# The last sequence's bonus takes a PSUM bank behind the first half's four pairs of chunks, and the order of all engines is made anew

### What does this kernel compute?

```python
xa = _ln(x, ln1_w, ln1_b)
sx = jnp.concatenate([state[:, 1:2] - xa[:, :1], xa[:, :-1] - xa[:, 1:]], axis=1)
xxx = jnp.tanh((xa + sx * maa_x) @ maa_w1).reshape(b, l, 5, DM)
xxx = jnp.einsum('blfd,fde->blfe', xxx, maa_w2)
xm = xa[:, :, None] + sx[:, :, None] * (maa_stack + xxx)
...
w = jnp.exp(-jnp.exp(time_decay + jnp.tanh(xw @ td_w1) @ td_w2)).reshape(b, l, h, s_)
r = (xr @ Wr.T).reshape(b, l, h, s_)
k = (xk @ Wk.T).reshape(b, l, h, s_)
v = (xv @ Wv.T).reshape(b, l, h, s_)
g = jax.nn.silu(xg @ Wg.T)
def step(s, rkvw):
    r_t, k_t, v_t, w_t = rkvw
    a = k_t[..., :, None] * v_t[..., None, :]
    out = jnp.einsum('bhi,bhij->bhj', r_t, u * a + s)
    s = a + w_t[..., :, None] * s
    return (s, out)
...
og = ((og - m) / jnp.sqrt(va + 1e-05)).reshape(b, l, e) * gn_w + gn_b
x1 = x + og * g @ Wo.T
xc = _ln(x1, ln2_w, ln2_b)
sx2 = jnp.concatenate([state[:, 0:1] - xc[:, :1], xc[:, :-1] - xc[:, 1:]], axis=1)
xk2 = xc + sx2 * ffn_maa_k
xr2 = xc + sx2 * ffn_maa_r
rr = jax.nn.sigmoid(xr2 @ Wfr.T)
kk = jnp.square(jax.nn.relu(xk2 @ Wfk.T))
return x1 + rr * (kk @ Wfv.T)
```

### What was edited?

The first half's pairs of the last sequence take slots 0, 1, 2, 3 in place of 0, 1, 3, 4, and the bonus takes slot 4 in place of 2; the waits of `spread_last`, `bonus_sum` and `gather_last` follow the new owners of the banks. The lists of calls of GpSimd, ScalarE, VectorE and TensorE are put in another order over the whole program, and the places and counts of the filler matmuls change. The diff is cut to the banks, the waits, the ends of the lists of ScalarE and TensorE, and VectorE's list from sequence 2's last chunks on; the lists ahead of these are reordered in the same manner.

```diff
@@ -161,9 +161,9 @@
             return pv[:, (10 * b + slot) % 3]
 
         def pair_bank(u, h):
-            return value_bank(LAST, 6 + u if h else u if u < 2 else u + 1)
-
-        bonus_bank_last, gather_bank_last = value_bank(LAST, 2), (value_bank(LAST, 5), value_bank(LAST, 10))
+            return value_bank(LAST, 6 + u if h else u)
+
+        bonus_bank_last, gather_bank_last = value_bank(LAST, 4), (value_bank(LAST, 5), value_bank(LAST, 10))
 
         def pair_cols(u, h):
...
@@ -768,10 +768,10 @@
             squares_last(1)
             head_std_last(1)
             token_std_last(0)
+            norm2_last(0)
             token_std_last(1)
-            norm2_last(0)
+            load_table(ACT.Tanh)
             norm2_last(1)
-            load_table(ACT.Tanh)
             relu_last(0)
             relu_square_last(0)
             receptance_tanh_last(0)
...
@@ -1066,151 +1066,151 @@
...
-            mix(3, V)
+            scan(2, 6)
+            scan(2, 7)
             mix(3, W)
-            scan(2, 6)
             residual(1)
             moments(1)
-            kv(2, 7)
-            mix(3, K)
-            scan(2, 7)
-            finish(0)
-            mix(3, R)
             bonus_out(2)
             wkv_out(2)
+            mix(3, V)
+            mix(3, K)
+            mix(3, R)
+            finish(0)
+            head_rstd(2)
+            normalise_heads(2)
             shift2(1)
+            mix2_k(1)
+            mix2_r(1)
+            kv_last(0, 0)
+            kv_last(1, 0)
             mix_g(3)
-            mix2_k(1)
-            head_rstd(2)
-            mix2_r(1)
-            normalise_heads(2)
-            kv_last(0, 0)
+            residual(2)
+            kv_last(2, 0)
+            moments(2)
             scan_last(0, 0)
-            kv_last(1, 0)
             scan_last(1, 0)
-            kv_last(2, 0)
             scan_last(2, 0)
-            residual(2)
             kv_last(3, 0)
-            moments(2)
             scan_last(3, 0)
+            finish(1)
+            bonus_out(3)
             kv_last(0, 1)
-            finish(1)
             carry_in(0)
-            bonus_out(3)
             scan_last(0, 1)
-            kv_last(1, 1)
             wkv_last(0)
             shift2(2)
-            carry_in(1)
             mix2_k(2)
             mix2_r(2)
+            kv_last(1, 1)
+            kv_last(2, 1)
+            carry_in(1)
+            kv_last(3, 1)
             scan_last(1, 1)
-            kv_last(2, 1)
-            kv_last(3, 1)
             carry_in(2)
             carry_in(3)
             scan_last(2, 1)
             scan_last(3, 1)
             gate(3)
+            head_rstd_last(0)
             wkv_last(1)
-            head_rstd_last(0)
             normalise_heads_last(0)
             gate_last(0)
             head_rstd_last(1)
+            residual_last(0)
             normalise_heads_last(1)
+            moments_last(0)
             gate_last(1)
-            residual_last(0)
-            moments_last(0)
-            residual_last(1)
             rstd_last(0)
             normalise2_last(0)
+            finish(2)
+            residual_last(1)
             moments_last(1)
-            finish(2)
+            shift2_last(0)
             rstd_last(1)
             normalise2_last(1)
...
@@ -1420,10 +1420,14 @@
                         pe.wait_ge(scan_done, CHUNKS * LAST)
                     elif u == 1:
                         pe.wait_ge(vr_ready, LAST)
+                    elif u == 2:
+                        pe.wait_ge(o_ready, LAST)
                     else:
-                        pe.wait_ge(scan_done, CHUNKS * LAST + 2 * unit(u - 2, 0))
-                elif u < 2:
-                    pe.wait_ge(scan_done, CHUNKS * LAST + 2 * unit(u + 2, 0))
+                        pe.wait_ge(scan_done, CHUNKS * LAST + 2 * unit(0, 0))
+                elif u == 0:
+                    pe.wait_ge(scan_done, CHUNKS * LAST + 2 * unit(3, 0))
+                elif u == 1:
+                    pe.wait_ge(vr_ready, B)
                 elif u == 2:
                     pe.wait_ge(o_ready, LAST + 1)
                 else:
@@ -1441,7 +1445,7 @@
                     pe.wait_ge(bonus_ready, HALVES)
                 pe.wait_ge(rk_ready, b + 1)
                 if b == LAST:
-                    pe.wait_ge(o_ready, LAST)
+                    pe.wait_ge(scan_done, CHUNKS * LAST + 2 * unit(1, 0))
                 else:
                     pe.wait_ge(scan_done, CHUNKS * b + 6)
                 bank = bonus_bank_last if b == LAST else value_bank(b, 8)
@@ -1467,7 +1471,7 @@
                     keep_clock(keep, pair_bank(2, 1))
                 pe.wait_ge(p_ready, CHUNKS * LAST + unit(2 * a + 1, h))
                 if a == 0 and h == 0:
-                    pe.wait_ge(vr_ready, B)
+                    pe.wait_ge(scan_done, CHUNKS * LAST + 2 * unit(2, 0))
                 elif a == 0:
                     pe.wait_ge(scan_done, CHUNKS * LAST + 2 * unit(1, 1))
                 for g in range(G):
@@ -1475,6 +1479,11 @@
                                           rec_last[:, h, G * a + g].rearrange("p q t -> p (q t)"), start=(a == 0),
                                           stop=(a == HALVES - 1))
                 mm.then_inc(gather_done, 1)
+
+            def idle_last(count):
+
+                pe.wait_ge(x1_ready, LAST)
+                keep_clock(count, pc[:, 0])
 
             def var_last(h):
...
             spread_last(0, 0)
+            spread_last(1, 0)
+            spread_last(2, 0)
             lora_out_g(3)
-            var_(2)
-            spread_last(1, 0)
-            project_k(3)
-            unblock_rstd(2)
+            out_product(2)
+            ffn_k(1)
             project_r(3)
-            ffn_k(1)
-            spread_last(2, 0)
-            out_product(2)
+            ffn_r(1)
             spread_last(3, 0)
-            ffn_r(1)
-            spread_last(0, 1)
             ffn_v(1)
             bonus_sum(3)
+            spread_last(0, 1)
             tr2(2)
-            spread_last(1, 1)
             gather_last(0, 0)
             gather_last(0, 1)
             project_g(3)
+            spread_last(1, 1)
             spread_last(2, 1)
             spread_last(3, 1)
             ffn_k(2)
             ffn_r(2)
             var_last(0)
             gather_last(1, 0)
-            gather_last(1, 1, keep=2)
+            idle_last(1)
+            gather_last(1, 1)
             keep_clock(3, pv[:, 0])
             var_last(1)
-            keep_clock(2, pv[:, 0])
             out_product_last(0)
-            keep_clock(1, pv[:, 0])
+            ffn_v(2)
             out_product_last(1)
-            ffn_v(2)
             tr2_last(0)
-            keep_clock(2, pv[:, 0])
+            keep_clock(3, pv[:, 0])
             tr2_last(1)
             ffn_k_last(0)
             ffn_r_last(0)

```

More of the change, by code:

```diff
@@ L359, in _ @@
             scale_w1()
+            rstd_1(1, 2)
             mixed(0, W)
-            rstd_1(1, 2)
+            mixed(0, R)
             mixed(0, K)
-            mixed(0, R)
             mixed(0, GT)
+            rstd_1(2, B)
+            rk_product(0)
             product(0, 0)
-            rk_product(0)
-            rstd_1(2, B)
             product(0, 1)
-            product(0, 2)
             mixed(1, W)
             mixed(1, V)
+            mixed(1, K)
+            product(0, 2)
             product(0, 3)
+            v_low(1)
             mixed(1, R)
-            mixed(1, K)
             product(0, 4)
-            v_low(1)
             product(0, 5)
@@ L381, in _ @@
             product(1, 0)
+            rk_product(1)
             product(1, 1)
-            rk_product(1)
             product(1, 2)
+            mixed(2, W)
             product(1, 3)
-            mixed(2, W)
             mixed(2, V)
-            product(1, 4)
             gate_product(0)
             mixed(2, K)
+            mixed(2, R)
+            product(1, 4)
             product(1, 5)
             v_low(2)
+            rstd_2(0)
             product(1, 6)
             product(1, 7)
-            rstd_2(0)
-            mixed(2, R)
             mixed(2, GT)
@@ L399, in _ @@
             product(2, 1)
+            rk_product(2)
             product(2, 2)
-            rk_product(2)
-            gate_product(1)
             product(2, 3)
             product(2, 4)
-            mixed(3, W)
+            gate_product(1)
             product(2, 5)
-            mixed(3, V)
-            rstd_2(1)
             product(2, 6)
             product(2, 7)
+            rstd_2(1)
+            mixed(3, W)
+            mixed(3, V)
             mixed(3, K)
@@ L413, in _ @@
             mixed(3, R)
+            gate_product(2)
             finish_add(0)
-            gate_product(2)
             mixed(3, GT)
+            rstd_2(2)
             rk_product(3)
@@ L661, in _ @@
             td_tanh(0)
+            round_spreaders(0)
+            decay_rates(0)
+            round_spreaders(2)
             take_v_high(0)
-            decay_rates(0)
```

(195 more changed lines are left out.)

35 lines of the change are left out of this document (15 added, 20 removed).

### Where does the old version spend its time?

How to read it: one execution, slowest core, us unless ns; L and a number is a source line. 1 busy time by engine, 2 the same in 40 slices (tenths; PEclk the granted TensorE clock), 3 DMA queues, 4 the chain that set the end, 5 groups by cost and what they waited for, 6 DMA issues and landing times.

```text
span 147.0 us, 2480 instructions
## 1 busy us (share of the span) xinstructions
PE 135.7 (92%) x876; PEld 101.8 (69%) x876; DVE 122.0 (83%) x238; ACT 77.4 (53%) x180; POOL 86.6 (59%) x94
## 2 busy tenths in 40 slices
PE   6789899999999999999999999999999997999591
PEld 5566678866784857784778785759787675668390
DVE  0358979999978999999999999677699999498942
ACT  3476385562614583547979221696844705703560
POOL 4201912899997869987293869990299716700300
PEclk9999999999999999999999999999999999999999
DMA  3999300000000000000000000002000000010202
GB/s 112 318 277 341 132 4 2 0 2 0 4 0 0 0 0 4 0 2 0 0 4 0 0 0 0 4 0 71 0 2 0 4 0 2 13 62 0 71 0 71
DMA packets 6836, 5.54 MB, mean 38 GB/s; under 512 B 1828, under 2 KB 6564, under 8 KB 6824
## 3 DMA queue, kind: packets, MB, share of 16 engines
q1 hardware_dynamic: 6528, 5.29, 11.3%
q10 hardware_dynamic: 296, 0.09, 0.3%
HBM read 4.33 MB, written 1.05 MB: 37 GB/s over the span
## 4 chain that ended last, share of the span: by engine, by line
PE 64%; POOL 10%; DVE 8%; issue 8%; ACT 5%; DMA 2%; POOLq 0%; DVEq 0%; ACTq 0%
PE pa L1229 12%; PE pc L1236 9%; PE pv L1411 7%; PE pc L1229 5%; PE pa L1317 4%; PE pv L1459 3%; POOL rec L316 3%; PE pv L1243 2%; DMA x_sb<-in_x 2%; PE pa L1297 2%; PE pa L1277 2%; PE pc L1494 2%; PE pa L1494 2%; PE pa L1285 2%; POOL xm L295 2%
## 5 line engine op out<-in xcount | busy, mean ns | idle before, releaser
L316 POOL TENSOR_TENSOR rec<-rec,r_sb 128x512 f32<-128x512 f32 x24 | 30.7, 1291 | 7.2 <-ACT r_sb L548 4.1
L295 POOL TENSOR_TENSOR xm<-xm,xa 128x512 f32<-128x512 f32 x19 | 22.4, 1189 | 15.4 <-DVE xm L835 9.9
L875 DVE TENSOR_TENSOR_SCAN rec<-decay,pv 128x512 f32<-128x512 f32 x24 | 28.9, 1210 | 0.2
L867 DVE TENSOR_TENSOR pv<-pv,k_sb 128x510 f32<-128x510 f32 x24 | 15.9, 685 | 1.8 <-ACT pv L521 1.7
L835 DVE SCALAR_TENSOR_TENSOR xm<-pa,vec_sb,sx 128x256 f32<-128x256 f32 x32 | 13.3, 472 | 0.9 <-PE pa L1317 0.9
L325 POOL TENSOR_TENSOR rec<-rec,r_sb 128x512 f32<-128x512 f32 x8 | 10.1, 1274 | 5.5 <-DVE rec L907 5.3
L1243 PE MATMUL pv<-blank 128*128 128x256 f32 x40 | 12.2, 444 | 1.1 <-POOL decay_last L351 1.1
L1411 PE MATMUL pv<-v_hi,spread_r 128*128 128x512 f32 x24 | 12.2, 508 | 0.0
L907 DVE TENSOR_TENSOR_SCAN rec<-decay_last,pv 128x256 f32<-128x256 f32 x16 | 10.0, 670 | 1.2 <-issue 1.1
L1243 PEld LDWEIGHTS pv<-blank 128*128 128x128 f32 x40 | 8.3, 222 | 3.7 <-issue 1.4
L332 POOL TENSOR_TENSOR gated<-scaled,g_sb 128x512 f32<-128x512 f32 x3 | 3.8, 1274 | 9.7 <-issue 9.7
(11 more groups left out here) (194 smaller groups left out, 331.7 us busy)
## 6 DMA issues: line engine op xcount, KB each, us to landing
out<-y_sb SPq DMA_DIRECT2D x3, 256.0 KB, 2.1
x_sb<-in_x SPq DMA_DIRECT2D x2, 256.0 KB, 4.4
x_sb<-in_x SPq DMA_DIRECT2D x1, 512.0 KB, 5.3
w_sb<-in_w SPq DMA_DIRECT2D x1, 256.0 KB, 4.3
Wv_sb<-in_Wv SPq DMA_DIRECT2D x1, 256.0 KB, 5.4
Wk_sb<-in_Wk SPq DMA_DIRECT2D x1, 256.0 KB, 5.5
Wr_sb<-in_Wr SPq DMA_DIRECT2D x1, 256.0 KB, 5.1
Wg_sb<-in_Wg SPq DMA_DIRECT2D x1, 256.0 KB, 4.4
```

Of the source, the lines that this page charges most:

```text
L295: nc.gpsimd.tensor_tensor(xm[j][:, n % 2], xm[j][:, n % 2], xa[:, n % 2, :, 1:L + 1], ALU.add).then_inc(xm_ready[j], 1)
L316: nc.gpsimd.tensor_tensor(rec[:, b % 2, c], rec[:, b % 2, c], r_b, ALU.mult).then_inc(p_ready, 1)
L867: nc.vector.tensor_tensor(v_c, v_c, k_b, ALU.mult).then_inc(a_ready, 1)
L875: nc.vector.tensor_tensor_scan(rec[:, b % 2, c].rearrange("p q t -> p (q t)"), decay[:, b % 2, c // G].rearrange("p q t -> p (q t)"), valu ...
```

### How long did it take before?

| | us |
|---|---|
| time, median of 3 (lowest to highest) | 148.55 (148.45 to 148.63) |
| time of the profiled execution | 148.75 |
| its span | 147.0 |
| PE busy | 135.7 (92%) |
| DVE busy | 122.0 (83%) |
| ACT busy | 77.4 (53%) |
| POOL busy | 86.6 (59%) |

### What happened to the run time?

The edit cost 1.4% of the run time.

| | us |
|---|---|
| before, median of 4 (lowest to highest) | 148.5 (148.21 to 148.63) |
| changed, median of 4 (lowest to highest) | 150.82 (150.58 to 151.81) |
| ratio changed to before | 1.0136, 95% interval 1.0078 to 1.0195 |
| profiled execution of the changed kernel, its span | 150.87, 149.1 |

The kernel became slower by 1.4%.

The account below looks back on a forecast made before the run. It took VectorE to set the pace until the last scan near 124.8 us, then one chain. 148.55 - 0.65 (gaps) - 0.97 (normalisation wait) + 0.4 (projection) = 147.3 us, range 145.7 to 148.9.

Parts of the forecast that it names:

- VectorE's stretch up to the last scan: VectorE until about 124.8 us: almost never idle, busy time unchanged, so only its gaps can change; 0.65 us gained.
- The tail: Chain behind the last scan: 0.97 us gained as GpSimd's addition ends before the second normalisation, against 0.4 us charged.
- wait for GpSimd's addition: Second half's normalisation, 1.38 us against 0.41: 0.97 us read as waiting for the 1.26 us addition finishing sequence 2.
- The 0.4 us for the down projection: TensorE, tail: charge for sequence 2's 1.89 us projection ahead of the last output projection, mostly replacing fillers and gate waiting.
- three named gaps: VectorE idle 1.10 us before the last sequence's first scan, 1.17 and 0.98 before sequence 2's bonus and gather; a fifth gained.
- The moved bonus: Last sequence: lets its first three pairs stand in three banks at once, part of the 0.65 us gained from gaps.
- The stated way to be slower: Projection delays the second half by its full 1.89 us against 0.97 freed, middle gaps stay: 149.5 us; slower overall 0.22.

### Why was the prediction wrong?

The forecast was 147.3 us, faster than before; it came out at 150.82 us, slower by 1.4% (before: 148.5 us). Two steps of it failed: it had no term for TensorE's clock, and it held that VectorE's stretch up to the last scan could only gain.

**The main cause is the clock.** In all four timed runs of the changed kernel TensorE's mean granted clock was below full. In the profiled one it stood at 0.50 of full, 1.2 GHz, from about 9.8 to 13.2 us, behind an idle stretch of 1.38 us. Run ten times more, the changed kernel took 149.06 us in the three runs at full clock and 150.7 us in the four at a mean of 0.989. So about 1.6 us of the 2.3 us are this. Nothing behind it takes it up: a profile at full clock (with two fillers back at the start) has every milestone compared 1.7 us earlier, from the first mix to the end. The forecast put the clock at nothing, and the profile of before does show full clock in every slice. But that profile and the four timed runs beside it were lucky in this: in the later runs before itself was at the lower clock in 22 of 60 and then took 149.8 to 150.3 us. Where the clock fell in runs without a profile is not known. That the removed fillers bring the fall is not shown. Without them before was at the lower clock in 6 of 20 runs; with them put back the changed kernel was in 7 of 16, against 11 of 14 without. Why the changed kernel falls more often than before stays open.

**At full clock it is 0.6 us slower than before, not 1.2 us faster.** Point by point:

- *The tail.* The forecast read 0.97 us of the second half's normalisation as a wait for GpSimd's addition, expected the new order to end it, and charged 0.4 us for the down projection of sequence 2 moved ahead. The mechanism was right and the size too small. The second normalisation went from 1.38 to 0.41 us. With the new tail alone in the kernel before, the time was 147.25 us against 148.49 us at full clock, a gain of 1.2 us where 0.57 us had been forecast. The 0.4 us for the down projection came to nothing that the trace shows: TensorE ran it in the place of fillers, and the second output projection then still waited 0.61 us for its gate. How the rest of the gain divides between fewer fillers and the new places of the residuals was not told apart.
- *VectorE up to the last scan.* The forecast said that "the instructions are nearly the same, so no busy time goes", that only gaps can change there, and that a fifth of the three named gaps is gained, 0.65 us. At full clock this is the step that failed. The same instructions can take longer. In the first 84 us three subtractions with both inputs in SBUF now start beside a product of GpSimd and take 0.92, 1.46 and 0.93 us, where they took 0.67 to 0.68 us: 1.3 us of the delay. It is the kind of collision that the forecast had read in the tail, and it has no term for it elsewhere. With before's lists up to the middle of sequence 2 and the changed ones behind, the subtractions were back at 0.67 us and the kernel took 147.13 us, 1.9 us less than the changed one with two fillers at full clock (149.03). So the first part of the new lists costs 1.9 us. That much is tested. The 1.3 us of the collisions are read from the traces, and about 0.6 us is more idle time, in which a new wait of 1.96 us for ScalarE's k near 23 us stands against waits that went.
- *The gaps around the first pair.* The three named (1.17, 0.98, 1.10 us) did close, all but 0.30 us, and new ones of 0.36, 1.76 and 2.53 us opened between 98 and 104 us. They look like the cause of the loss and are not: the kernel with before's lists up to the middle of sequence 2, at 147.13 us, has 1.71 and 2.54 us of them. Shortening the last to 1.08 us by an earlier call on ScalarE made the kernel 0.6 us slower, since it delayed the work that TensorE needed next.
- *The moved bonus.* It was to let the first three pairs stand in three banks at once. It did (six scans in a row of 3.58 us), but the banks are no gain by themselves. Put alone into before they cost 1.7 us at full clock (150.05 against 148.36 us): the first pair of the second half then waits for the scan of pair 3, and TensorE, which runs its list in order, stood idle 1.96 us. The changed order moves that pair behind other work, which hides the wait.
- *The stated way to be slower* was the down projection delaying the second half. It gave a like time (149.5 us) by a cause that did not occur: the tail became 1.7 us shorter, 18.3 us in place of 20.0 us.

The sum at full clock, from before: 148.4 to 148.5 us, less 1.2 us for all that lies behind the middle of sequence 2, plus 1.9 us for what lies ahead of it, is 149.1 to 149.2 us; the lower clock makes it 150.7 us. Both terms come from the one kernel of 147.13 us, so the sum divides the difference and does not prove it a second time. The 1.2 us alone have a second witness, the new tail put alone into before (147.25 us).

The Trainium skill, "SBUF — State Buffer", section "Who interferes with whom", says that a VectorE instruction with two SBUF inputs contends with a GpSimd instruction that reads SBUF, and that the order of issue decides which of two that contend is blocked. This case agrees: the subtraction that started at 50.16 us, while GpSimd was busy to 51.08 us, took 1.46 us, that is the 0.92 us to wait and about 0.54 us more.

### What carries over to other kernels?

When a change reorders whole lists, follow it from the start: 1.7 us lost at a lower clock near 10 us were still 1.7 us at the end, and the gaps of 1.76 and 2.53 us on the way did not absorb them. Look over the whole span for each instruction form whose mean grew (here one group from 676 to 1002 ns), and lay GpSimd's timeline beside it, before adding up gaps. Read the granted clock of every timed run: four runs at one clock level against four at another measured a difference of 2.3 us, of which 0.6 us are left at equal clock.

### What did the runs show of the hardware?

- One kernel has two levels of time by the granted clock. Before took 148.2 to 148.8 us at a mean of 0.998 or more and 149.8 to 150.3 us at 0.988 or 0.989, with nothing between. Two profiles of the same kernel (before without two fillers) with the same idle stretch of 1.38 us had 1.00 throughout in one, and 0.50 from 8.9 to 12.3 us in the other.
- A fall does not need a long idle stretch just ahead of it. In a profile of the changed kernel at a mean of 0.977 the clock fell a second time from 59.9 to 63.3 us, and in the 18 us before that TensorE's longest idle stretches were 0.45 and 0.33 us.
- The Trainium skill, "TensorE: Matmul & The Clock Gate", section "What's actually happening", says of the start of a kernel that the number of matmuls at the lower clock varies from run to run of one kernel. Here each profile began at full clock and the fall came later, but whether it came varied from run to run in the same way: in 22 of 60 runs of before.
- Where GpSimd and VectorE meet, the start decides who pays. In before the subtraction of 48.56 us took 0.67 us, and GpSimd's product, begun at 48.72 us, took 1.64 us in place of 1.27 us. In the changed kernel the product began first (49.81 us) and took 1.27 us, and the subtraction, begun at 50.16 us, took 1.46 us. Timelines of VectorE and GpSimd in before:

```profile
48.56 0.67 DVE L828 TENSOR_TENSOR sx<-xa 128x512 f32<-128x512 f32 x1
...
48.72 1.64 POOL L316 TENSOR_TENSOR rec<-rec,r_sb 128x512 f32<-128x512 f32 x1 [0.37 <-DVE rec L875]
```
